# The last key tile goes straight into group 0's stack, and loads move to another queue

## What was changed

The parts of the last keys (job k7) go straight from SBUF to group 0's stack, in six transfers, in place of being read back from DRAM. GpSimd issues the queries of the second own tile for groups 0 to 3 and the other three tiles of group 0's second half of keys. Group 0's shift rows are one transfer on SyncE; the other groups' are one on GpSimd. The early pieces are 12 and not 24: the first eight of group 0 and the first four of group 1. The shift of group 0 stands behind one further piece and not two.

```diff
 def attention_plan():
-    ahead = [("S", u, n) for qt in range(NQT) for u in range(FIRST) for n in range(qt * HG, (qt + 1) * HG)][:EARLY]
+    ahead = ([("S", 0, n) for n in range(SECOND)] + [("S", 1, n) for n in range(HG)])[:EARLY]
...
-        queue.insert(min(at + (2 if u else 0), len(queue)), ("SHIFT", u))
+        queue.insert(min(at + (2 if u else 1), len(queue)), ("SHIFT", u))
...
-EARLY, START = FIRST * HG + 2 * HG, 10
+EARLY, START = SECOND + HG, 10
...
+        def shift_rows(eng, u):
+
+            slot = u % NSTK
+            eng.wait_ge(S["s_read"], S_AT[("SHIFT", u)] + 1)
+            eng.dma_start(q_stk[slot][KR:KR + 2, :, :].rearrange("r h s -> r (h s)"), shift_t[slot][:, :]).then_inc(shift_in[slot] if u else shift0_in, 16)
...
 # SyncE
+            def last_keys(n, k, blocks):
+
+                sp.wait_ge(S[("hi_r", "mid_r", "low_r")[k]], n + 1)
+                for b in blocks:
+                    sp.dma_start(k_stk[0][b * HD:(b + 1) * HD, :, (T - 1) * P:],
+                                 part[buffer_of(n)][0:GF, 0, place(n, k), :]).then_inc(k7_in, 16)
 
             for n in range(len(JOBS)):
+                if n == len(JOBS) - 1:
+                    last_keys(n, 0, (2, 4, 5))
+                    last_keys(n, 1, (1, 3))
+                    last_keys(n, 2, (0,))
                 write_parts(n)
...
-                elif n == JOBS.index((OWN[1], "q")) + 1:
-                    written(JOBS.index((OWN[1], "q")))
-                    for u in range(SECOND_EARLY):
-                        load_queries(u, P, QS, tile1_in[u])
-            written(*range(len(JOBS) - 3, len(JOBS)))
-            for u in range(SECOND_EARLY):
-                load_keys(u, HALF, SEQ, second_in[u])
-            for u in range(SECOND_EARLY, FIRST):
-                load_queries(u, P, QS, tile1_in[u])
+            written(sp, *range(len(JOBS) - 3, len(JOBS)))
+            load_keys(sp, 1, HALF, SEQ, second_in[1])
             for e in PLAN:
-                if e[0] == "SHIFT":
-                    sp.wait_ge(S["s_read"], S_AT[("SHIFT", e[1])] + 1)
-                    u = SECOND_EARLY + e[1]
-                    if u < FIRST:
-                        load_keys(u, HALF, SEQ, second_in[u])
-                    if e[1] == 1:
-                        for u in range(FIRST, NSTK):
-                            load_whole(u)
...
+                if e == ("SHIFT", 0):
+                    shift_rows(sp, 0)
+                    for u in range(2, FIRST):
+                        load_keys(sp, u, HALF, SEQ, second_in[u])
+                    for u in range(FIRST, NSTK):
+                        load_whole(u)
...
 # GpSimd
             rstd_of(T - 1, 2)
+            q4, k5, k6 = range(len(JOBS) - 4, len(JOBS) - 1)
+            written(pool, q4)
+            for u in range(2):
+                load_queries(g, u, P, QS, tile1_in[u])
             for n in range(1, NSTK):
                 ones_row(n)
...
+            written(pool, k5, k6)
+            load_keys(g, 0, HALF, SEQ - P, second_in[0])
+            for u in range(2, FIRST):
+                load_queries(g, u, P, QS, tile1_in[u])
...
 # TensorE
                 elif u < FIRST and n == SECOND:
                     pe.wait_ge(second_in[u], 16 * NPARTS)
+                    if u == 0:
+                        pe.wait_ge(k7_in, 16 * NT)
...
-            early_pieces(2)
+            early_pieces(1)
...
-            early_pieces(EARLY - 13)
```

More of the change, by code:

```diff
@@ L167 @@
 EARLY_AT = (0, 5, EARLY - 5)
-SECOND_EARLY = 2
 def build(nc, x_d, wq0_d, w0r_d, biases_d, wff_d, lb0_d, wq_d, wk_d, wv_d, wo_d, w1m_d, lb1_d,
@@ L310, in build @@
         shift_in = [sem(f"shift_in{n}") for n in range(NSTK)]
+        k7_in, shift0_in = sem("k7_in"), sem("shift0_in")
         x_t = x_d.rearrange("(t p) e -> t p e", p=P)
@@ L314, in build, with of_group, load_queries, load_keys @@
         block = ctx.enter_context(nc.Block())
+        def of_group(parts, u):
+            return parts[u % 2, u // 2].rearrange("m (d h) s -> (m d) h s", h=HG)
+        def load_queries(eng, u, q0, q1, done):
+            at = 0
+            for n in range(NPARTS, 0, -1):
+                eng.dma_start(q_stk[u % NSTK][at:at + n * HD, :, q0:q1],
+                              of_group(qparts_d, u)[0:n * HD, :, q0:q1]).then_inc(done, 16)
+                at += n * HD
+        def load_keys(eng, u, k0, k1, done):
+            at = 0
+            for n in range(NPARTS, 0, -1):
+                eng.dma_start(k_stk[u % NSTK][at:at + n * HD, :, k0:k1],
+                              of_group(kparts_d, u)[(NPARTS - n) * HD:, :, k0:k1]).then_inc(done, 16)
+                at += n * HD
+        def shift_rows(eng, u):
+            slot = u % NSTK
+            eng.wait_ge(S["s_read"], S_AT[("SHIFT", u)] + 1)
+            eng.dma_start(q_stk[slot][KR:KR + 2, :, :].rearrange("r h s -> r (h s)"), shift_t[slot][:, :]).then_inc(shift_in[slot] if u else shift0_in, 16)
+        def shift_landed(eng, u):
+            if u == 0:
+                eng.wait_ge(shift0_in, 16)
+            else:
+                eng.wait_ge(shift_in[u % NSTK], (u // NSTK + (u % NSTK > 0)) * 16)
+        def written(eng, *jobs):
+            for n in jobs:
+                eng.wait_ge(parts_out[buffer_of(n)], parts_written(n))
         @block.sync
@@ L354, in write_parts @@
                                  part[buffer_of(n)][half * GF:(half + 1) * GF].rearrange("r c m s -> r (c m) s")).then_inc(parts_out[buffer_of(n)], 16)
[L356 to L373, removed]
             def load_whole(u):
@@ L378, in load_whole @@
                     sp.wait_ge(S["x_full"], X_AT[("X", u - NSTK, T - 1)] + 1)
[L379 to L384, removed]
+                load_queries(sp, u, 0, QS, first_in[u % NSTK])
+                load_keys(sp, u, 0, SEQ, first_in[u % NSTK])
+            def last_keys(n, k, blocks):
[3 more added lines that the diff above has]
+                                 part[buffer_of(n)][0:GF, 0, place(n, k), :]).then_inc(k7_in, 16)
             for n in range(len(JOBS)):
+                if n == len(JOBS) - 1:
+                    last_keys(n, 0, (2, 4, 5))
+                    last_keys(n, 1, (1, 3))
+                    last_keys(n, 2, (0,))
                 write_parts(n)
                 if n == JOBS.index((T // 2 - 1, "k")):
-                    written(n - 1, n)
+                    written(sp, n - 1, n)
                     sp.wait_ge(S["wq_r"], 1)
@@ L396, in _ @@
                             sp.wait_ge(S["p2_full"], T)
-                        load_queries(u, 0, P, first_in[u])
-                        load_keys(u, 0, HALF, first_in[u])
-                elif n == JOBS.index((OWN[1], "q")) + 1:
-                    written(JOBS.index((OWN[1], "q")))
-                    for u in range(SECOND_EARLY):
-                        load_queries(u, P, QS, tile1_in[u])
-            written(*range(len(JOBS) - 3, len(JOBS)))
-            for u in range(SECOND_EARLY):
-                load_keys(u, HALF, SEQ, second_in[u])
-            for u in range(SECOND_EARLY, FIRST):
-                load_queries(u, P, QS, tile1_in[u])
-            for e in PLAN:
-                if e[0] == "SHIFT":
-                    sp.wait_ge(S["s_read"], S_AT[("SHIFT", e[1])] + 1)
-                    u = SECOND_EARLY + e[1]
-                    if u < FIRST:
-                        load_keys(u, HALF, SEQ, second_in[u])
-                    if e[1] == 1:
-                        for u in range(FIRST, NSTK):
-                            load_whole(u)
-                        sp.wait_ge(S["v_full"], T)
-                        sp.dma_start(wo_raw[:, :, :], wo_d.rearrange(rows, p=P)).then_inc(S["wo_in"], 16)
+                        load_queries(sp, u, 0, P, first_in[u])
+                        load_keys(sp, u, 0, HALF, first_in[u])
+            written(sp, *range(len(JOBS) - 3, len(JOBS)))
+            load_keys(sp, 1, HALF, SEQ, second_in[1])
+            for e in PLAN:
+                if e == ("SHIFT", 0):
[4 more added lines that the diff above has]
+                        load_whole(u)
+                    sp.wait_ge(S["v_full"], T)
+                    sp.dma_start(wo_raw[:, :, :], wo_d.rearrange(rows, p=P)).then_inc(S["wo_in"], 16)
                 elif e[0] == "X" and e[2] == T - 1 and e[1] + NSTK < GROUPS:
@@ L520, in _ @@
             rstd_of(T - 1, 2)
+            q4, k5, k6 = range(len(JOBS) - 4, len(JOBS) - 1)
+            written(pool, q4)
+            for u in range(2):
+                load_queries(g, u, P, QS, tile1_in[u])
             for n in range(1, NSTK):
                 ones_row(n)
[L524 to L530, removed]
+            written(pool, k5, k6)
+            load_keys(g, 0, HALF, SEQ - P, second_in[0])
+            for u in range(2, FIRST):
+                load_queries(g, u, P, QS, tile1_in[u])
             for e in PLAN:
-                if e[0] == "SHIFT":
-                    shift_rows(e[1])
+                if e[0] == "SHIFT" and e[1]:
```

(6 more changed lines are left out.)

## The program it belongs to

```python
xn = _layernorm(x, axis=-1)
q, k, v = (proj(w) for w in (wq, wk, wv))        # 32 heads of 16
q, k = _apply_rope(q, sin, cos), _apply_rope(k, sin, cos)
scores = jnp.einsum('bnth,bnsh->bnts', q, k) * (1.0 / math.sqrt(h))
scores = jnp.where(causal, scores, -jnp.inf)
attn = jax.nn.softmax(scores, axis=-1)
out = jnp.einsum('bnts,bnsh->bnth', attn, v)
```

## The kernel as it stood

| | before |
|---|---|
| time, median of 3 runs | 274.75 us (272.55 to 277.82) |
| time of the profiled execution | 272.85 us |
| its span on the slowest core | 270.9 us |
| TensorE busy | 230.7 us (85%) |
| VectorE busy | 200.5 us (74%) |
| ScalarE busy | 128.5 us (47%) |
| GpSimd busy | 120.5 us (44%) |
| TensorE's share of the chain that ended last | 57% |
| VectorE's, and DMA's | 19%, 10% |

### Its profile

The page is one execution under the profiler, slowest core; times in us unless marked ns, Lnnn a source line. Parts: engine busy times, 40 slices in busy tenths (PEclk is TensorE's granted clock), DMA queues, the critical chain, the costliest instruction groups (busy, mean ns, idle before and its releaser), DMA issues.

```text
span 270.9 us, 4762 instructions; the slowest of 8 cores (265.4 to 270.9 us)
## 1 busy us (share of the span) xinstructions
PE 230.7 (85%) x1629; PEld 154.7 (57%) x1629; DVE 200.5 (74%) x492; ACT 128.5 (47%) x239; POOL 120.5 (44%) x119
## 2 busy tenths in 40 slices
PE   0656986999989999999886996449999899999974
PEld 0344764777767878788564751015656566666542
DVE  2666499899999998879899289674788988883101
ACT  3477256843646454531524541005587655766320
POOL 4027374795577889988313800012317512313000
PEclk9987699999999999999999899555999999999997
DMA  7996047400102202022266035624997530000002
GB/s 167 284 299 199 0 134 181 148 8 1 40 20 59 58 2 58 0 66 69 57 122 155 2 87 124 135 66 87 199 224 142 105 50 4 0 3 3 0 2 77
DMA packets 32613, 23.30 MB, mean 86 GB/s; under 512 B 23501, under 2 KB 27085, under 8 KB 32206
## 3 DMA queue, kind: packets, MB, share of 16 engines
q1 hardware_dynamic: 32078, 22.97, 35.5%
q0 software_dynamic: 512, 0.03, 0.1%
HBM read 18.50 MB, written 4.46 MB: 85 GB/s over the span
## 4 chain that ended last, share of the span: by engine, by line
PE 57%; DVE 19%; DMA 10%; issue 5%; ACT 3%; POOL 3%; SPq 2%; DVEq 0%; POOLq 0%; ACTq 0%
PE ps L564 20%; PE ps L774 8%; PE ps L754 7%; PE ps L726 7%; PE ps L570 4%; DMA raws<-in_wk 4%; DVE ps L1150 3%; DMA raw<-in_w0r 2%; PE ps L576 2%; PE ps L671 2%; DVE ps L1168 2%; PE ps L814 2%; DMA k_stk<-kparts 2%; DVE stat L1109 1%; PE ps L760 1%
## 5 line engine op out<-in xcount | busy, mean ns | idle before, releaser
L1072 ACT ACTIVATE probs<-ps 128x1024 f32<-128x1024 f32 (+3 forms) x64 | 43.6, 710 | 49.7 <-PE ps L754 36.3
L1385 DVE CUSTOM_DVE_ANT_0 masked<-ps,stair 128x512 bf16<-128x512 f32 x64 | 41.5, 687 | 12.3 <-PE ps L726 11.9
L726 PE MATMUL ps<-k_stk,q_stk 96*128 96x512 bf16 x96 | 37.5, 423 | 5.8 <-DMA k_stk<-kparts 2.9
L488 POOL TENSOR_TENSOR prod_av<-pe,qkv 128x1024 f32<-128x1024 f32 x15 | 35.7, 2395 | 10.3 <-ACT pe L963 10.3
L477 POOL TENSOR_TENSOR prod_qk<-qkv 128x1024 f32<-128x1024 f32 x16 | 37.9, 2380 | 4.3 <-DVE ps L1168 3.2
L754 PE MATMUL ps<-q_stk,k_stk 98*128 98x256 bf16 (+5 forms) x256 | 31.9, 241 | 2.3 <-DMA q_stk<-shift_t 2.3
L754 PEld LDWEIGHTS ps<-q_stk,k_stk 98*128 98x128 bf16 x256 | 20.6, 100 | 12.9 <-DMA q_stk<-shift_t 3.2
L542 POOL TENSOR_SCALAR_AFFINE_SELECT probs<-probs 128x512 f32<-128x512 f32 x16 | 10.2, 638 | 39.6 <-ACT probs L1072 39.6
L448 POOL TENSOR_TENSOR rstd<-vare,neg_half 128x1 f32<-128x1 f32 x16 | 8.8, 550 | 40.1 <-DVE vare L1114 37.6
L529 POOL DMA_DIRECT2D q_stk<-shift_t x16 | 8.5, 535 | 38.0 <-DVE shift_t L1403 38.0
L774 PE MATMUL ps<-probs,vpad 128*32 128x256 f32 (+5 forms) x512 | 24.4, 311 | 0.0
(11 more groups left out here) (170 smaller groups left out, 526.3 us busy)
## 6 DMA issues: line engine op xcount, KB each, us to landing
kparts<-part SPq DMA_DIRECT2D x16, 192.0 KB, 3.4
xs<-in_x SPq DMA_DIRECT2D x8, 256.0 KB, 5.3
k_stk<-kparts SPq DMA_DIRECT2D x8, 192.0 KB, 3.4
k_stk<-kparts SPq DMA_DIRECT2D x12, 128.0 KB, 4.1
k_stk<-kparts SPq DMA_DIRECT2D x4, 384.0 KB, 5.9
raws<-in_wq SPq DMA_DIRECT2D x4, 256.0 KB, 4.8
raws<-in_wff SPq DMA_DIRECT2D x4, 256.0 KB, 9.3
raws<-in_wk SPq DMA_DIRECT2D x1, 1024.0 KB, 9.5
```

The costliest lines, as they stand in the source:

```text
L488: g.tensor_tensor(prod_av[:, d:d + h], pe0[:, d:d + h].unsqueeze(2).broadcast_to([P, h, HKV, HD]), val.unsqueeze(1).broadcast_to([P, h, HK ...
L726: te.matmul(bank, q_stk[u % NSTK][0:KR, h, qt * P:(qt + 1) * P], k_stk[u % NSTK][0:KR, h, kh * HALF:(kh + 1) * HALF], start=True, stop=Tru ...
L1072: sc.activation(probs[:, n % P_RING, :, q0:QS], src, ACT.Exp, scale=SM_SCALE).then_inc(S["x_read"], 1)
L1385: v.tensor_tensor_reduce(masked[:, k % 2, :], src, stair[:, :], 1.0, -3.0e38, ALU.add, ALU.max, col).then_inc(S["s_read"], 1)
```

## Forecast, written ahead of the run

A chain of transfers was taken to set the time up to the first full scores, then TensorE. The terms -5.4 + 2.8 + 0.8 = -1.8 us gave 272.9 us, range 268.5 to 277.0.

## Timing with the edit

New time over old: 1.0127, so slower.

| | before | after |
|---|---|---|
| time, median | 274.86 us (272.55 to 277.82, 4 runs) | 277.34 us (276.0 to 281.24, 4 runs) |
| ratio to before | | 1.0127, 95% interval 1.0075 to 1.0179 |
| time of the profiled execution, its span | 272.85, 270.9 us | 276.0, 274.2 us |

The change made the kernel 1.3% slower. What is compared are distances between two events on the same core, as means over all 8 cores.

A forecast was written before the change was run, and what follows sets the result against it.

The forecast's parts named there:

- The chain of transfers: Before the first full scores: direct transfer of the last keys brings four scores 4.9 us earlier, one shift transfer saves 0.5; -5.4.
- The 12 pieces on TensorE: Among the attention steps: 12 early score pieces moved out of the wait cost TensorE 0.23 us each, 2.8 us in all.
- Group 1's shift coming closer to its use: In the attention: moved pieces fill VectorE, so group 1's shifts come later, closer to their use; estimated at 0.8 us.
- The clock: In the stretch after the first scores: the clock of 0.55 was expected again, only earlier; no term in the sum.
- The strongest way to the other side: VectorE becomes the limit and GpSimd's larger loads issue about a microsecond slower each: keys at 172, time 278 us.

## Looking back

### Why the prediction was wrong

The kernel came out 1.3% slower (277.34 us; ratio 1.0127, 1.0075 to 1.0179), where 272.9 us, a small gain, was forecast. The main cause is that the change cut the early score pieces, those that TensorE does before the last keys are there, from 24 to 12. With 20 of them and all else as changed, the kernel took 268.62 us; with the old plan of 24 and the new transfers, 268.21; before took 273.18 in the same comparison. With 12, the shifts (the rows that a group's full scores wait for) leave too late: from the issue of group 1's shift to its use TensorE had 3.9 us of work, where before it had 7.8, and the transfer took 7.6.

- **The chain of transfers, forecast at -5.4 us: the sum was right, its parts weren't.** The forecast let the direct transfer of the last keys bring group 0's last score pieces forward by 4.9 us, and the shift in one transfer save 0.5 more. From the first early piece to the first full score the cores took 34.8 us in place of 40.2, which is 5.4. But only 3.6 us of it (rounded) lie ahead of those last pieces, and 1.7 behind them. Putting back the read from DRAM alone cost 3.3 us. The shift gained more than one issue: from the copy on VectorE to the first full score the cores took 3.0 us in place of 4.9. SyncE issued it 0.2 us after that copy began, where GpSimd had taken 0.8 us and then two issues (slowest cores). That the sum came out exactly is luck.
- **The 12 pieces on TensorE, forecast at +2.8 us: right in kind and about in size.** The forecast let them move from the wait into the attention, at 0.23 us each. The attention, from the first full score to the last, took 8.4 us longer. What is left of that after idle time and clock is 2.4 us.
- **Group 1's shift coming closer to its use, forecast at +0.8 us: this step failed.** It was named, put down as an estimate with no row behind it, and with the clock that follows it was the largest loss. The reason given was that the 12 moved pieces fill VectorE and so make the shift late, and they didn't: between the first full score and group 1's shift it was busy for 4.49 of 6.1 us on the slowest core. TensorE's own order made the shift late. It stood behind four of group 0's full score steps and not behind one, and was issued 6.9 us after the first full score and not 2.8. There it met the loads: it took 7.6 us as a mean over the cores, where before it had taken 3.3. On the slowest core it took 8.90 us, and TensorE stood still for 5.1 us. As a mean over the cores this one wait was 3.8 us, and the idle time in the attention went from 2.3 to 6.6 us. The trace of before had what was needed to see it: group 2's shift took 7.98 us in the chain of one of its cores, and cost only 0.22 us because it was sent early enough. The forecast had only looked at the first shift, 3.29 us in a stretch where the DMA engines' share was 0.37.
- **The clock, forecast as "again, only earlier": wrong.** The stretch at the half clock behind the first full scores was to move along and no other to come. On seven of the eight cores the clock fell once more; as a mean over all, the time at 1.2 GHz in the attention went from 7.2 to 10.6 us, which costs 1.7 us. On the slowest core the granted clock was 0.70 in the 9.3 us after TensorE had stood still for 5 us. The Trainium skill, "TensorE: Matmul & The Clock Gate", Part 1, says that the throttled state is the default and activity releases it. By that rule an idle hollow can be paid twice, and this trace agrees on those seven cores.
- **"The strongest way to the other side", VectorE as the limit and slow issues on GpSimd, at 278 us: the number came close, the cause wasn't this.** VectorE was busy 60.59 of 88.2 us in the attention. GpSimd issued its three loads of keys in 1.65 us and they landed in time: the score pieces started at 168.21, and 168.5 was forecast.

A second explanation was that the loads, now issued in one go behind group 0's shift, made the wait. When most of them were held until group 1's shift had landed (with the output weights sent first), group 1's wait went and group 2's shift took 10.26 us in its place on the slowest core, and TensorE stood still for 6.88 us; the kernel took 277.8 us, 2.0% over before. When 20 pieces were early and the burst stayed, group 2's shift still took 7.5 us, but it had a lead of 8.1, and idle time fell to 1.2 us. So the loads decide which shift is slow, and the plan decides whether anyone waits for it. How much of the idle time would stay with no loads at all in that stretch wasn't tried, nor was a plan with 12 early pieces and more of group 1's ahead of the first full score.

The piece ahead of group 0's shift matters too. With 20 early pieces it was one that needed keys not yet there, and the full scores came 2.3 us later than with 12. A version with 20 early pieces and the shift directly behind group 0's last piece wasn't run.

### What to carry to other kernels

A wait on the critical path is also free room for other engines: before work is moved out of it to shorten a chain, ask where that work will run, and whether the engine there has room. When results are sent ahead through a DMA queue, count the lead that the consumer has, and hold it against the slowest transfer in the same stretch of the trace, under the loads that will be in flight, and not against the fastest. If a wait moves to the next transfer when a burst is moved, what is short is the lead.

### What the runs showed of the hardware that was not expected

- A transfer of 4 KB can take 1.8 or 10.3 us. In the run with 12 early pieces, the output weights sent first and the loads held until group 1's shift had landed, group 0's shift took 1.81 us at 172.59 on SyncE's queue, and group 2's took 10.26 us among the held loads, although GpSimd issued it on its own queue. A queue of its own didn't keep it clear of SyncE's loads. The Trainium skill, "DMA: Bandwidth & Descriptors", section "Queues, rings and completion order", says that each DMA engine takes turns between the queues that have work for it, a packet at a time. By that rule a small transfer would be slowed by another queue but not held until that queue is empty; the trace agrees as far as it is slowed (8.90 us in the changed kernel, where the DMA engines' share in the last 5 us was 1.14), and no run here shows how the turns are taken.
- One idle hollow of 5 us in TensorE was enough to bring the half clock back in the middle of dense work: 0.70 on average over the following 9.3 us, where TensorE was busy for 9.25. Shorter hollows at the same place went either way: 2.60 us on one core was followed by another stretch at the half clock, 2.61 us on another wasn't.
